# Centring a layer norm through its weights, and a layer's end in another order, in a decoder block on eight cores

## The chip, the cores and the metric

The kernel runs on all 8 cores of one Trainium2 chip, one program for all, each core with data of its own. The metric is the device time of the slowest core in microseconds (us), lower is better. The cores exchange nothing.

## What is computed

The input x is 16 sequences of 64 rows with 256 values; each has a context of 1601 rows with 192 values. Three layers are added to x, each behind a layer norm without weights:

```python
x = x + cross_attention(layernorm(x), ctx)   # 16 heads of 16: softmax(q k^T / 4) v, then proj_w, proj_b
x = x + self_attention(layernorm(x))         # kqv = x W_kqv^T; rotary q, k; rms norm; causal softmax; W_proj^T
x = x + ffn(layernorm(x))                    # h1 = x W1^T + b1;  h2 = h1 W2^T + b2   (no nonlinearity between)
```

A layer norm subtracts each row's mean and divides by its standard deviation. As h1 goes into h2 without a nonlinearity, W1 and W2 can be multiplied ahead of the data (`w12`), and so can W_proj with that product (`wp12`).

## The kernel before, in words

Each core has two sequences: its x is one tile of 128 rows (2 x 64) by 256 values, and its context two batches of 1601 keys. Every engine's instructions are written out by hand, with semaphores between them (`done[...]`).

**Cross attention, the first 85 us.** TensorE makes keys and values of a batch from the context, split in bf16 high and low parts (`ctx_hl`, made by ScalarE, VectorE and GpSimd). 24 copies of SBUF to SBUF for each batch (`stack_k`, SyncE queue) lay k's parts beneath one another in `k_flat`. For each batch, TensorE makes all scores once for their maxima (`a_unit`, L757, reduced by VectorE at L1053), then once more by key tiles (`b_tile`, L777), ScalarE takes exponentials (L580), and `pv_tile` (L794) sums values into `o_ps`. Two more rows of `k_flat` hold ones, laid there by two copies on SyncE's queue (L373, L375). The first batch's exponentials stand beside the second batch's maxima; those of the second batch (13 tiles) are the last long stretch. VectorE copies the sums out with `o_out` (L1074).

**Weights.** Behind the copies of keys SyncE's queue loads w1 and w2T in four pieces each, in turns, each behind the one before (L389, L392), then W_kqv^T in three, W_proj^T and W_proj. VectorE sums w1's rows (L1120), scales (L1122), subtracts the mean (L1124), sums b1 times w2T over eight tiles (`b12`, L1128 and seven of L1131) and splits w1 in bf16 high and low parts (L1136, L1138) over w2T's own room; only then comes `o_out(1)`. GpSimd splits w2T (L502, L504) and adds the halves of W_kqv^T (L509). `w12_part` (L840) multiplies 16 steps of three bf16 matmuls in pieces given by FILL, put where TensorE would wait.

**Self attention and the end.** TensorE turns the sums (L902), takes W_kqv's column means with a matrix of ones (L906), and VectorE subtracts them (L1152). x1 is made twice: turned (`x_turn`, from wp, attT and xb) as input of k, q, and in rows (`xproj`) for the norm. k and q come from the turned x1 without a norm, because their rms norm removes the scale; v comes later from a turned normalized copy (`normed`, L1014, `xnT`). VectorE rotates k and q, scales them, TensorE turns them (L936, L941). Then four groups j of heads, one behind another: a causal mask (L951) and four small products with 32 rows each (L956), a row maximum (L1215) and a shift (L1220) on VectorE, exponentials on ScalarE (L654), turned weights (L964), products with v laid out by blocks (`v_diag`, L981). VectorE scales y by the inverse sums (L1254), TensorE turns it (L825), ScalarE copies it to yT (L681), then yT times W_proj^T (`yproj`, L989), the sum x2 (L1261), its norm, and the end: (xT w12 + yT wp12) times rstd plus x2 and biases (L1269).

## Time and profile before

| | us |
|---|---|
| median of 3 runs | 123.05 (119.03 to 132.7) |
| the profiled execution | 121.07 |
| span of its slowest core (core 1) | 119.3 |
| around the span (launch, end) | 1.77 |
| spans of all cores | 113.9 to 119.3 |
| busy on core 1: TensorE, VectorE, ScalarE, GpSimd | 103.5, 83.2, 62.3, 39.4 |

The span runs from the first to the last instruction of one core. A row of a timeline has the start in us from the span's start, the duration in us, the engine (PE is TensorE, PEld its weight loads, DVE is VectorE, ACT is ScalarE, POOL is GpSimd, SPq is SyncE's queue), the line, the operation, out<-in and how many; in brackets the idle time ahead of it and what ended it. Names are the program's tensors: `within(...)` lays later tensors into the room of the early ones, so w1 stands as ctx_f, w12, wp12, y, yT and x2 as k_hi, w2_hl, qT and kTm as k_lo, w1_hl as w2T_sb, and sc and pT as ctx_hl. A matmul in fp32 stands in the trace as two instructions.

### The profile page before, as it was taken

The numbers are of one execution on the slowest core, as the hardware profiler recorded it, in microseconds if no ns is written. First come the engines' busy times: TensorE is split into PE (matmuls) and PEld (weight loads), VectorE is DVE, ScalarE is ACT, GpSimd is POOL, SyncE is SP. The second block draws the span as 40 slices with busy tenths as digits, with TensorE's granted clock in tenths as the row PEclk, the third lists the DMA queues.
The fourth block names the chain that finished last, engine by engine and source line by source line (L and its number), as shares of the span: only waits on it lengthen the run. The fifth ranks groups of instructions, "written<-read, shape, count | busy, mean of one in ns | idle before, by whom it ended". The sixth has DMA issues, their size and how long they took to land.

```text
span 119.3 us, 3652 instructions; the slowest of 8 cores (113.9 to 119.3 us)
## 1 busy us (share of the span) xinstructions
PE 103.5 (87%) x1570; PEld 74.6 (63%) x1570; DVE 83.2 (70%) x130; ACT 62.3 (52%) x98; POOL 39.4 (33%) x47
## 2 busy tenths in 40 slices
PE   6739989899798999989999979999435999999990
PEld 2214449785564668657775769978424698867970
DVE  0203997278989989766688907999995329967651
ACT  4235856683343344776655588989900022297310
POOL 8349958787650000200000000999100004400010
PEclk9976999999999999999999999999995589999999
DMA  4899948899972377673615464744000000000001
GB/s 94 161 290 299 300 128 131 219 223 267 200 185 50 70 162 166 162 163 90 175 36 162 107 138 136 171 115 157 0 5 0 0 0 0 0 5 0 0 0 44
DMA packets 9618, 13.75 MB, mean 115 GB/s; under 512 B 1380, under 2 KB 7652, under 8 KB 9602
## 3 DMA queue, kind: packets, MB, share of 16 engines
q1 hardware_dynamic: 9602, 13.52, 45.6%
q8 instruction: 12, 0.20, 0.8%
q14 instruction: 4, 0.03, 0.1%
HBM read 8.37 MB, written 0.13 MB: 71 GB/s over the span
## 4 chain that ended last, share of the span: by engine, by line
PE 41%; DVE 32%; issue 13%; ACT 5%; DMA 5%; POOL 1%; POOLq 1%; SPq 0%; DVEq 0%; ACTq 0%
DVE max_part L1053 8%; PE s_ps L757 6%; PE s_ps L741 6%; DMA ctx_f<-ctx 5%; PE o_ps L794 5%; PE s_ps L777 4%; PE s_ps L706 4%; DVE k_lo L1029 4%; DVE k_hi L1131 4%; DVE k_hi L1128 3%; PE o_ps L741 2%; DVE w2T_sb L1138 2%; DVE w_mean L1120 2%; DVE ctx_f L1124 2%; PE m_ps L741 2%
## 5 line engine op out<-in xcount | busy, mean ns | idle before, releaser
L1053 DVE TENSOR_REDUCE max_part<-s_ps 128x1 f32<-128x800 f32 (+1 forms) x32 | 30.5, 985 | 5.2 <-PE s_ps L757 5.2
L580 ACT ACTIVATE probs<-s_ps 128x1024 f32<-128x1024 f32 (+1 forms) x26 | 25.7, 1028 | 7.7 <-PE s_ps L777 7.4
L757 PE MATMUL s_ps<-k_flat,q_stack 96*128 96x512 bf16 x64 | 15.8, 334 | 1.8 <-DVE max_part L1053 1.5
L794 PE MATMUL o_ps<-probs,v_ones 128*32 128x64 f32 (+1 forms) x832 | 16.1, 222 | 0.6 <-ACT probs L580 0.4
L794 PEld LDWEIGHTS o_ps<-probs,v_ones 128*32 128x32 f32 (+1 forms) x832 | 12.7, 110 | 5.5 <-issue 4.0
L777 PE MATMUL s_ps<-q_stack,k_flat 98*128 98x128 bf16 (+1 forms) x208 | 15.1, 220 | 0.3 <-ACT q_stack L529 0.2
L777 PEld LDWEIGHTS s_ps<-q_stack,k_flat 98*128 98x128 bf16 (+1 forms) x208 | 11.8, 99 | 2.3 <-ACT q_stack L529 0.7
L415 POOL TENSOR_TENSOR rstd<-rstd,mhalf 128x1 f32<-128x1 f32 x3 | 2.2, 722 | 30.3 <-DVE rstd L1010 30.3
L502 POOL TENSOR_SCALAR k_lo<-w2T_sb 128x2048 bf16<-128x2048 f32 x1 | 1.9, 1897 | 25.5 <-DMA w2T_sb<-w2T 25.5
L706 PE MATMUL s_ps<-ctx_hl,wkv_hi 128*128 128x400 bf16 (+1 forms) x24 | 7.2, 373 | 2.8 <-ACT ctx_hl L529 2.6
L757 PEld LDWEIGHTS s_ps<-k_flat,q_stack 96*128 96x128 bf16 x64 | 5.2, 98 | 5.3 <-issue 2.8
L741 PE MATMUL s_ps<-wkv_hi,ctx_hl 128*128 128x256 bf16 x42 | 7.7, 273 | 0.0
L541 ACT ACTIVATE k_hi<-s_ps,small_sb 128x400 bf16<-128x400 f32 (+1 forms) x8 | 4.5, 594 | 4.0 <-PE s_ps L706 4.0
L529 ACT ACTIVATE v_ones<-s_ps 128x512 f32<-128x512 f32 x7 | 4.2, 598 | 4.5 <-PE s_ps L741 4.5
L504 POOL TENSOR_TENSOR k_lo<-w2T_sb,k_lo 128x2048 bf16<-128x2048 f32 x1 | 6.2, 6215 | 0.1
L1029 DVE SCALAR_TENSOR_TENSOR k_lo<-s_ps,small_sb,k_hi 128x400 bf16<-128x400 f32 (+1 forms) x8 | 4.9, 631 | 1.8 <-ACT k_hi L541 1.8
L706 PEld LDWEIGHTS s_ps<-ctx_hl,wkv_hi 128*128 128x128 bf16 x24 | 2.4, 106 | 5.7 <-issue 3.6
L840 PE MATMUL m_ps<-k_lo,w2T_sb 128*128 128x256 bf16 x24 | 3.8, 312 | 2.2 <-DVE w2T_sb L1138 2.2
L741 PE MATMUL s_ps<-wkv_lo,ctx_hl 128*128 128x256 bf16 x28 | 5.3, 272 | 0.0
L496 POOL TENSOR_TENSOR xb<-x_sb,xb 128x256 f32<-128x256 f32 x1 | 0.7, 726 | 13.7 <-DVE xb L1113 13.7
L858 PE MATMUL s_ps<-warm 128*128 128x512 bf16 x12 | 4.2, 518 | 1.2 <-DVE warm L1082 1.2
L1021 DVE TENSOR_TENSOR ctx_hl<-ctx_f,ctx_hl 64x400 bf16<-64x400 f32 (+1 forms) x2 | 2.1, 1066 | 4.3 <-ACT ctx_hl L529 4.3
(180 smaller groups left out, 211.6 us busy)
## 6 DMA issues: line engine op xcount, KB each, us to landing
ctx_f<-ctx SPq DMA_DIRECT2D x6, 400.0 KB, 6.0
...
ctx_f<-w SPq DMA_DIRECT2D x4, 256.0 KB, 4.0
w2T_sb<-w2T SPq DMA_DIRECT2D x4, 256.0 KB, 4.4
...
```

Of the source, the lines that this page charges most:

```text
L504: nc.gpsimd.tensor_tensor(w2_hl[:, 1, :, :], w2T_sb, w2_hl[:, 0, :, :], ALU.subtract).then_inc(done["w2_hl"], 1)
L529: return nc.scalar.activation(dst, src, ACT.Copy)
L541: nc.scalar.activation(k_hi[:, b, g, k0:k1], slot(("k", b, u))[2][:, 0:k1 - k0], ACT.Identity, bias=k_bias[:, g:g + 1]).then_inc(khi_done, 1)
L580: nc.scalar.activation(probs[0:rows, i % PROBS, :], bank[0:rows, :], ACT.Exp).then_inc(free[name], 1)
L706: mm = pe.matmul(bank[:, 0:k1 - k0], w[:, 0, wi, P * g:P * g + P], ctx_hl[:, b, at, k0:k1], start=start and m == 0, stop=stop and m == len ...
L741: mm = pe.matmul(bank[0:keys, C * j:C * j + C], ctx_hl[:, b, at, P * t:P * t + keys], w[:, 1, wi, :], start=(m == 0), stop=(m == len(TERMS ...
L757: mm = pe.matmul(bank[:, at:at + w], lhs, k_stack[0:STACK, b, pair, HALF * half + at:HALF * half + at + w], start=True, stop=True)
L777: mm = pe.matmul(bank[0:keys, P * pair:P * pair + P], k_stack[:, b, pair, P * t:P * t + keys], q_stack[:, b, pair, :, :].rearrange("r h n ...
L794: mm = pe.matmul(o_ps[32 * j:32 * j + 32, N * g:N * g + N], v_ones[0:keys, b, t, VW * h:VW * h + 32], probs[0:keys, i % PROBS, N * h:N * h ...
L1029: V.scalar_tensor_tensor(out=k_lo[:, b, g, k0:k1], in0=bank[:, 0:k1 - k0], scalar=k_bias[:, g:g + 1], in1=k_hi[:, b, g, k0:k1], op0=ALU.ad ...
L1053: V.tensor_reduce(max_part[:, pair, half:half + 1], bank[:, 0:HALF_KEYS[half]], AX.X, ALU.max).then_inc(free[name], 1)
L1131: V.scalar_tensor_tensor(out=b12_rows, in0=w2T_sb[:, o, :], scalar=b1_cols[:, o:o + 1], in1=b12_rows, op0=ALU.mult, op1=ALU.add).then_inc( ...
```

## The change

- **Centring.** The means of w1's and W_kqv's rows are no longer subtracted. In their place VectorE's new `middle` (a sum, then one scalar_tensor_tensor) centres xb, wp and W_proj^T along their 256 outputs (`xb_mid`, `wp_mid`, `wprojT_mid`), so that the turned x1 is centred as it is made. W_proj is not loaded any more: TensorE turns `wprojT_mid` four times and ScalarE copies it.
- **Split of w1** goes from VectorE (L1136, L1138) to GpSimd, behind `b12`. The first step of `b12` becomes a tensor_tensor with a broadcast.
- **Loads.** w2T's first piece goes ahead of the first key copies, its others between the two batches' copies; w1's four pieces stand between the second batch's copies, without waits on one another. The first of those copies also waits for the second batch's context splits. The copies of ones go from SyncE's queue to ScalarE's.
- **v** comes from the turned, centred x1 right behind q, scaled by rstd in the copies that lay out `v_diag`; the normed copy and its turn are gone.
- **Scores.** The masks are written first, then the 16 small products in the order sequence, then group j, over four PSUM banks; VectorE takes maxima and shifts over 512 columns, two groups at a time.
- **y** is made turned (`y_parts`, v_diag as weights); the inverse sums are laid out by rows, turned by TensorE, copied, and VectorE multiplies both (`yT`). The eight pieces of FILL are now six; `b12_sum` goes behind the last `pv_tile`, and `wp12_part(0)` ahead of the turned weights.

```diff
-FILL = (2, 3, 13, 14, 14, 15, 16, 16)
+FILL = (2, 3, 4, 11, 14, 16)
...
-    if _t == KT - 1:
-        PHASE_YZ.append(("b12",))
...
+            load_w2(0)
...
-            sp.wait_ge(fills, FILLS)
...
+            for i in range(1, W12_STEPS):
+                load_w2(i)
             keys_ready(1, STACK_K[0])
+            sp.wait_ge(lo_done[1], CHUNKS)
+            sp.wait_ge(rest_done[1], CHUNKS)
             for j in range(PAIRS // 2):
                 stack_k(1, 0, j)
+                part = slice(W12_TILES * j, W12_TILES * (j + 1))
+                sp.dma_start(w1_sb[:, part, :], w1[:, part, :]).then_inc(w1_in, 16)
...
-            sp.wait_ge(lo_done[1], CHUNKS)
...
-                sp.dma_start(w1_sb[:, part, :], w1[:, part, :]).then_inc(w1_in, 16)
...
-                sp.dma_start(w2T_sb[:, part, :], w2T[:, part, :]).then_inc(w2_in, 16)
+            sp.dma_start(wprojT_sb[:, :, :], wprojT).then_inc(wprojT_in, 16)
...
-            sp.wait_ge(wkqv_in[2], 16)
-            sp.dma_start(wproj_sb[:, :, :], wproj).then_inc(wproj_in, 16)
...
+            pool.wait_ge(done["w2_hl"], 2)
+            pool.wait_ge(w1_in, 16 * W12_STEPS)
+            pool.wait_ge(done["b12"], OT)
+            nc.gpsimd.tensor_scalar(w1_hl[:, 0, :, :], w1_sb, 1.0, 0.0, ALU.mult, ALU.add).then_inc(done["w1_hl"], 1)
+            pool.wait_ge(done["w1_hl"], 1)
+            nc.gpsimd.tensor_tensor(w1_hl[:, 1, :, :], w1_sb, w1_hl[:, 0, :, :], ALU.subtract
+                                    ).then_inc(done["w1_hl"], 1)
...
+            act.wait_ge(fills, FILLS)
...
+            act.dma_start(k_flat[STACK:STACKM, 0, S:].rearrange("r (a s) -> r a s", s=S),
+                          first_row.broadcast_to([2, PAIRS - 1, S])).then_inc(ones_in, 16)
+            act.dma_start(k_flat[STACK:STACKM, 1, :].rearrange("r (a s) -> r a s", s=S),
+                          first_row.broadcast_to([2, PAIRS, S])).then_inc(ones_in, 16)
...
+            act.wait_ge(done["wproj_ps"], 1)
+            copy(wproj_sb[:, :, :], k_turn.rearrange("p (k j) -> p k j", k=2)).then_inc(done["wproj"], 1)
...
+                    nc.scalar.activation(v_diag[N * par:N * par + N, b, :].rearrange("p (a e) -> p a e", e=32)[:, :, cols],
+                                         v_bank[N * b:N * b + N, :].rearrange("p (a e) -> p a e", e=32)[:, :, cols],
+                                         ACT.Copy, scale=rstd[N * b:N * b + N, 0:1]).then_inc(done["v_diag"], 1)
...
+            act.wait_ge(done["v_ps"], 1)
+            act.wait_ge(fills, FILLS + 2)
+            act.wait_ge(done["rstd1"], 1)
+            v_rows(0)
+            v_rows(1)
...
-            act.wait_ge(done["qT_ps"], 1)
-            copy(qT, two(o_turn)).then_inc(done["qT"], 1)
-            act.wait_ge(done["xnT_ps"], 1)
-            copy(xnT, two(xn_turn)).then_inc(done["xnT"], 1)
...
+            for kk in range(2):
+                act.wait_ge(done["w12_ps"], kk + 1)
+                copy(w12[:, kk, :], w12_ps[kk]).then_inc(done[f"w12_{kk}"], 1)
...
+            pe.wait_ge(free["S0"], SLOTS.used["S0"])
+            pe.wait_ge(free["S1"], SLOTS.used["S1"])
+            pe.wait_ge(done["mids"], 3)
+            for kc in range(2):
+                for kj in range(2):
+                    mm = pe.transpose(k_turn[:, C * kc + P * kj:C * kc + P * kj + P],
+                                      wprojT_mid[:, kj, P * kc:P * kc + P], ident)
+            mm.then_inc(done["wproj_ps"], 1)
+            b12_sum()
...
-            pe.wait_ge(done["kq_sum"], 1)
-            pe.matmul(k_turn, ones[:, :], kq_sum, start=True, stop=True).then_inc(done["kq_mean"], 1)
+            for g in range(2):
+                pe.matmul(x_turn[:, P * g:P * g + P], xb_mid[:, P * g:P * g + P], ident, start=(g == 0), stop=False,
+                          skip_group_check=True)
+            w12_part(FILL[0], FILL[1])
...
+            w12_part(FILL[1], FILL[2])
...
-            w12_part(FILL[1], FILL[2])
-
+            pe.wait_ge(wkqv_in[2], 16)
+            pe.wait_ge(done["ffn_b"], 1)
+            times(v_bank, xT, wkqv_sb, slice(2 * C, 3 * C), "v_ps")
+            w12_part(FILL[2], FILL[3])
...
-            turn2(xn_turn, xn, "xn1", "xnT_ps")
-            w12_part(FILL[2], FILL[3])
...
+            for j in range(2):
+                pe.matmul(scores(j), identb[:, :], causal_b[:, :], start=True, stop=False, skip_group_check=True)
+            w12_part(FILL[3], FILL[4])
+            pe.wait_ge(done["v_diag"], 2 * B)
+            pe.matmul(scores(3), identb[:, :], causal_b[:, :], start=True, stop=False, skip_group_check=True)
             pe.wait_ge(done["kTm"], 2)
...
+            pe.matmul(scores(2), identb[:, :], causal_b[:, :], start=True, stop=False, skip_group_check=True)
+            pe.wait_ge(done["qT"], 1)
+            for g in range(2):
+                for b in range(B):
+                    for j in range(4):
+                        mm = pe.matmul(scores(j)[N * b:N * b + N, P * g:P * g + P].rearrange("p (a k) -> p a k", a=2),
...
-            for j in range(4):
+                        if g and b:
+                            mm.then_inc(done["s_ps"], 1)
+            w12_part(FILL[4], FILL[5])
+            wp12_part(0)
...
+                        for j in (j0, j0 + 1):
+                            at = 32 * (4 * g + j)
+                            mm = pe.matmul(y_turn[32 * j:32 * j + 32, P * g + N * b:P * g + N * b + N],
+                                           v_diag[:, b, at:at + 32], pT[:, 2 * j + g, N * b:N * b + N],
+                                           start=True, stop=True, skip_group_check=True)
```

The end of the change, on TensorE and then VectorE:

```diff
-            wp12_part(0)
-            turn2(k_bank[0], y_sb, "y", "yT_ps")
+
+            p_turn(0)
+            p_turn(1)
             wp12_part(1)
+            p_turn(2)
+            p_turn(3)
+            y_parts(0)
+            pe.wait_ge(done["p_inv"], 2)
+            for g in range(2):
+                mm = pe.transpose(y_spread[:, P * g:P * g + P], inv_rows[:, P * g:P * g + P], ident)
+            mm.then_inc(done["inv_ps"], 1)
+            y_parts(2).then_inc(done["y_ps"], 1)
+            for kk in range(2):
...
-            V.tensor_reduce(w1_mean[:, :], w1_sb, AX.X, ALU.add).then_inc(done["w1_mid"], 1)
...
-            V.tensor_scalar(w1_mean[:, :], w1_mean[:, :], 1.0 / C, None, ALU.mult).then_inc(done["w1_mid"], 1)
...
-            V.tensor_tensor(w1_sb, w1_sb, w1_mean[:, :].rearrange("p (t o) -> p t o", o=1).broadcast_to([P, OT, C]),
-                            ALU.subtract).then_inc(done["w1_mid"], 1)
...
-            V.tensor_scalar(b12_rows, w2T_sb[:, 0, :], b1_cols[:, 0:1], None, ALU.mult).then_inc(done["b12"], 1)
+            V.tensor_tensor(b12_rows, w2T_sb[:, 0, :], b1_cols[:, 0:1].broadcast_to([P, C]), ALU.mult
...
-            V.tensor_copy(w1_hl[:, 0, :, :], w1_sb).then_inc(done["w1_hl"], 1)
...
-            V.tensor_tensor(w1_hl[:, 1, :, :], w1_sb, w1_hl[:, 0, :, :], ALU.subtract).then_inc(done["w1_hl"], 1)
+            def middle(dst, src, first, n):
+
+                V.tensor_reduce(means[:, first:first + n], src, AX.X, ALU.add).then_inc(mean_step, 1)
...
+                V.scalar_tensor_tensor(out=dst, in0=means[:, first:first + n].rearrange("p (k o) -> p k o", o=1)
+                                       .broadcast_to([P, n, C]), scalar=-1.0 / C, in1=src, op0=ALU.mult, op1=ALU.add
+                                       ).then_inc(done["mids"], 1)
...
+            dve.wait_ge(done["xb"], 1)
+            middle(xb_mid.rearrange("p (k c) -> p k c", k=1), xb[:, :].rearrange("p (k c) -> p k c", k=1), 0, 1)
+            middle(wp_mid, wp_sb[:, :, :], 1, 2)
+            dve.wait_ge(wprojT_in, 16)
+            middle(wprojT_mid, wprojT_sb[:, :, :], 3, 2)
             o_out(1)
...
+            dve.wait_ge(done["b12_ps"], 1)
+            V.tensor_tensor(ffn_b, v_bank, b2_row, ALU.add).then_inc(done["ffn_b"], 1)
...
+            def shift(half):
+                dve.wait_ge(done["maxed"], half + 1)
+                V.tensor_tensor(sc[:, 8 * half:8 * half + 8, :].rearrange("p (j h) k -> p j h k", j=2), scores(half),
+                                maxima(half).rearrange("p j (h o) -> p j h o", o=1).broadcast_to([P, 2, 4, N]),
+                                ALU.add).then_inc(done["shifted"], 1)
...
+            dve.wait_ge(done["p_turn"], 2)
+            V.tensor_copy(pT[:, 2:4, :].rearrange("p a m -> p (a m)"), p_turned[1]).then_inc(done["pT1"], 1)
+            weight_sums(2)
+            weight_sums(3)
+            dve.wait_ge(done["summed"], 4)
...
+            V.tensor_copy(inv_rows.rearrange("p (h d) -> p h d", d=HD),
+                          p_sum[:, :].rearrange("p (h o) -> p h o", o=1).broadcast_to([P, H, HD])
+                          ).then_inc(done["p_inv"], 1)
...
+            dve.wait_ge(done["inv_ps"], 1)
...
+            V.tensor_copy(y_inv, y_spread).then_inc(done["y_inv"], 1)
...
+            V.tensor_tensor(yT.rearrange("p k m -> p (k m)"), y_turn, y_inv, ALU.mult).then_inc(done["yT"], 1)
```

VectorE from the first `o_out` (L1074) to x1 (ctx_f is w1's room, k_hi that of b12_rows). Before:

```order
L1074 COPY o_sb<-o_ps 128x4x64
L1120 TENSOR_REDUCE w_mean<-ctx_f 128x8
L1122 TENSOR_SCALAR w_mean<-w_mean 128x8
L1124 TENSOR_TENSOR ctx_f<-ctx_f,w_mean 128x2048
L1128 TENSOR_SCALAR k_hi<-w2T_sb,small_sb 128x256
L1131 SCALAR_TENSOR_TENSOR k_hi<-w2T_sb,small_sb,k_hi 128x256 x7
L1136 CAST w2T_sb<-ctx_f 128x2048
L1138 TENSOR_TENSOR w2T_sb<-ctx_f,w2T_sb 128x2048
L1074 COPY o_sb<-o_ps 128x4x64
L1143 RECIPROCAL o_inv<-s_ps 128x16
L1145 TENSOR_TENSOR att<-s_ps,o_inv 128x256
L1152 SCALAR_TENSOR_TENSOR wkqv_sb<-s_ps,wkqv_sb 128x512 x2
```

And now, where `o_out` is L1085:

```order
L1085 COPY o_sb<-o_ps 128x4x64
L1131 TENSOR_TENSOR k_hi<-w2T_sb,small_sb 128x256
L1135 SCALAR_TENSOR_TENSOR k_hi<-w2T_sb,small_sb,k_hi 128x256 x7
L1140 TENSOR_REDUCE means<-xb 128x1
L1142 SCALAR_TENSOR_TENSOR ctx_f<-means,xb 128x256
L1140 TENSOR_REDUCE means<-wp_sb 128x2
L1142 SCALAR_TENSOR_TENSOR ctx_f<-means,wp_sb 128x512
L1140 TENSOR_REDUCE means<-wprojT_sb 128x2
L1142 SCALAR_TENSOR_TENSOR ctx_hl<-means,wprojT_sb 128x512
L1085 COPY o_sb<-o_ps 128x4x64
L1154 TENSOR_TENSOR k_hi<-s_ps,rows_sb 128x256
L1158 RECIPROCAL o_inv<-s_ps 128x16
L1160 TENSOR_TENSOR att<-s_ps,o_inv 128x256
```

Ahead of the second `o_out` six instructions of 2048 columns or on w1's means are gone, and six of at most 512 columns have come; `ffn_b` (k_hi from s_ps and rows_sb) stands right behind it, and W_kqv's two are gone from behind att.

TensorE from the turns of k (L936) to the first turn of weights (L964); the pair of L951 and L956 comes four times. Before:

```order
L936 MATMUL s_ps<-const_sb,k_wide 128x128 x4
L941 MATMUL s_ps<-const_sb,ctx_hl 128x128 x2
L825 MATMUL s_ps<-const_sb,xn 128x128 x2
L840 MATMUL o_ps<-k_lo,w2T_sb 128x256 x3
L951 MATMUL s_ps<-causal_b,identb 128x256
L956 MATMUL s_ps<-k_lo 64x128 x4
L951 MATMUL s_ps<-causal_b,identb 128x256
L956 MATMUL s_ps<-k_lo 64x128 x4
```

And now, where L957 are the small products and L833 is `w12_part`, up to the turned weights (L983):

```order
L932 MATMUL s_ps<-const_sb,k_wide 128x128 x4
L937 MATMUL s_ps<-const_sb,ctx_hl 128x128 x2
L947 MATMUL s_ps<-causal_b,identb 128x256 x2
L833 MATMUL o_ps<-k_lo,w2T_sb 128x256 x9
L950 MATMUL s_ps<-causal_b,identb 128x256
L952 MATMUL s_ps<-causal_b,identb 128x256
L957 MATMUL s_ps<-k_lo 64x128 x16
L833 MATMUL o_ps<-k_lo,w2T_sb 128x256 x6
L844 MATMUL m_ps<-k_hi,wproj_sb 128x256 x2
L983 MATMUL s_ps<-const_sb,ctx_hl 128x128 x4
```

The turn of xn is gone, nine matmuls of `w12_part` stand ahead of the small products where three stood, and six more and half of wp12 (L844) stand ahead of the first turned weights.

VectorE from the shifts to x2. Before:

```order
L1220 TENSOR_TENSOR ctx_hl<-s_ps,row_max 128x256 x2
L1235 COPY ctx_hl<-s_ps 128x256
L1241 TENSOR_REDUCE p_sum<-ctx_hl 128x2x2x2
L1235 COPY ctx_hl<-s_ps 128x256
L1241 TENSOR_REDUCE p_sum<-ctx_hl 128x2x2x2
L1250 RECIPROCAL p_sum<-p_sum 128x16
L1254 TENSOR_TENSOR k_hi<-s_ps,p_sum 128x256
L1258 COPY k_hi<-m_ps 128x256
L1261 TENSOR_TENSOR k_hi<-s_ps,x 128x256
```

And now, where the shift is L1232:

```order
L1232 TENSOR_TENSOR ctx_hl<-s_ps,row_max 128x512
L1244 TENSOR_REDUCE p_sum<-ctx_hl 128x2x2 x2
L1251 COPY ctx_hl<-s_ps 128x256
L1244 TENSOR_REDUCE p_sum<-ctx_hl 128x2x2 x2
L1255 RECIPROCAL p_sum<-p_sum 128x16
L1257 COPY ctx_hl<-p_sum 128x256
L1261 COPY k_hi<-m_ps 128x256
L1263 COPY k_hi<-s_ps 128x256
L1266 TENSOR_TENSOR k_hi<-s_ps,k_hi 128x256
L1269 TENSOR_TENSOR k_hi<-s_ps,x 128x256
```

Between the last shift and x2 stood seven instructions; now there are ten (the two rows that end in x2 are two sums each), the last of which scales the turned y.

## Rows read from the trace of the kernel before

**Rows 1.** Cores: span in us, granted clock of TensorE.
```profile
core 1: 119.3 us, clock 0.957
...
core 6: 113.9 us, clock 1.000
```

**Rows 2.** Chain that ended last, core 1: start us, us, what.
```profile
65.13 2.83 DVE max_part L1053 x3
...
88.50 2.30 DVE w2T_sb L1138
```

**Rows 3.** Timeline of core 1, 83 to 98 us: start us, us, engine, line.
```profile
83.03 1.95 ACT L580 ACTIVATE probs<-s_ps 128x1024 f32<-128x1024 f32 x2 [0.20 <-PE o_ps L794]
...
88.06 0.65 PE L794 MATMUL o_ps<-probs,v_ones 65*32 65x64 f32 x32
...
90.71 0.42 DVE L1074 COPY o_sb<-o_ps 128x256 f32<-128x256 f32 x1
...
92.17 1.06 PE L902 MATMUL s_ps<-const_sb,o_sb 128*128 128x128 f32 x4
...
97.53 0.39 ACT L529 ACTIVATE xT<-s_ps 128x256 f32<-128x256 f32 x1 [1.74 <-PE s_ps L919]
```

**Rows 4.** Timeline of core 6, 87 to 93 us.
```profile
87.62 0.42 DVE L1074 COPY o_sb<-o_ps 128x256 f32<-128x256 f32 x1
...
92.15 0.38 ACT L529 ACTIVATE xT<-s_ps 128x256 f32<-128x256 f32 x1 [1.31 <-PE s_ps L919]
```

**Rows 5.** Window of core 1: stretch, us, then busy us (x) of PE, PEld, DVE, ACT, POOL, PEclk.
```profile
91.00:96.00 5.00, 5.00 (x18) 3.45 (x19) 1.83 (x5) 0.38 (x1) 0.00 (x0) 0.50 0.00 0
```

**Rows 6.** Timeline of core 1, VectorE and GpSimd, 76 to 83 us.
```profile
76.27 2.29 DVE L1124 TENSOR_TENSOR ctx_f<-ctx_f,w_mean 128x2048 f32<-128x2048 f32 x1
76.29 6.21 POOL L504 TENSOR_TENSOR k_lo<-w2T_sb,k_lo 128x2048 bf16<-128x2048 f32 x1
...
78.47 4.18 DVE L1128 TENSOR_SCALAR k_hi<-w2T_sb,small_sb 128x256 f32<-128x256 f32 x1
```

**Rows 7.** Timeline of core 6, VectorE alone, then GpSimd alone.
```profile
80.13 0.34 DVE L1128 TENSOR_SCALAR k_hi<-w2T_sb,small_sb 128x256 f32<-128x256 f32 x1
80.51 3.61 DVE L1131 SCALAR_TENSOR_TENSOR k_hi<-w2T_sb,small_sb,k_hi 128x256 f32<-128x256 f32 x7
...
70.73 1.90 POOL L502 TENSOR_SCALAR k_lo<-w2T_sb 128x2048 bf16<-128x2048 f32 x1 [22.13 <-DMA w2T_sb<-w2T]
72.71 4.11 POOL L504 TENSOR_TENSOR k_lo<-w2T_sb,k_lo 128x2048 bf16<-128x2048 f32 x1
```

**Rows 8.** Timeline of core 1, 101 to 109 us.
```profile
101.56 1.80 PE L840 MATMUL o_ps<-k_lo,w2T_sb 128*128 128x256 bf16 x15
...
103.16 0.42 PEld L936 LDWEIGHTS s_ps<-const_sb,k_wide 128*128 128x128 f32 x4
...
104.62 0.65 PE L956 MATMUL s_ps<-k_lo 32*64 32x128 f32 x8
...
105.33 0.42 DVE L1215 TENSOR_REDUCE row_max<-s_ps 128x4 f32<-128x256 f32 x1 [0.90 <-PE s_ps L956]
...
108.06 0.75 DVE L1220 TENSOR_TENSOR ctx_hl<-s_ps,row_max 128x256 f32<-128x256 f32 x2
```

**Rows 9.** Timeline of core 1, 109 to 115 us.
```profile
109.50 0.68 DVE L1241 TENSOR_REDUCE p_sum<-ctx_hl 128x8 f32<-128x512 f32 x1
...
113.46 1.03 PE L830 MATMUL s_ps<-wprojT_sb,k_hi 128*128 128x256 f32 x4
...
114.53 0.42 DVE L1261 TENSOR_TENSOR k_hi<-s_ps,x 128x256 f32<-128x256 f32 x1 [1.52 <-PE s_ps L830]
```

**Rows 10.** DMA issues by line: KB each, median us to landing.
```profile
w2T_sb<-w2T SPq DMA_DIRECT2D x4, 256.0 KB, 4.4
```

**Rows 11.** SyncE queue of core 1: the first copy of ones, the second batch's last copy.
```profile
34.42 0.72 SPq L373 DMA_DIRECT2D k_flat<-k_flat  x1
...
55.06 0.59 SPq L347 DMA_DIRECT2D k_flat<-k_hi  x1
```

213 lines of the change are left out of this document (67 added, 146 removed).

## The prediction

> **What bounds the kernel now.** First the spans of the cores: core 1 took 119.3 us at a mean granted clock of 0.957, core 6 did the same work in 113.9 us at full clock [rows 1]. Then the chain that ended last: between the second batch's last exponential and the end of the cross attention it runs through VectorE alone, and its last link there is w1's low half, from 88.50 to 90.80 [rows 2]. The timeline shows what waited. ScalarE's last exponential ended at 84.98 (83.03 + 1.95); the last products with values ran only at 88.06, behind the b12 product that stood ahead of them, and `o_out(1)` came at 90.71, when VectorE had done w1 [rows 3]. So VectorE held the path 5.7 us past the last exponential. TensorE idled meanwhile and was then granted 0.50 (1.2 GHz) from 91 to 96 us [rows 5]. That cost more: from `o_out(1)` to xT took 6.82 us on core 1 (90.71 to 97.53), 4.53 on core 6 (87.62 to 92.15) [rows 3, 4], thus 2.29 us for the clock. The other 3.09 us between these cores come from VectorE against GpSimd: on core 1 b12's first step took 4.18 us, on core 6 0.34 [rows 6, 7]. Behind xT come VectorE's rotations, then the heads' scores one group at a time, and a tail of short steps [rows 8, 9].
>
> **The second o_out.** VectorE loses w1's mean and split. What it has now, from the end of the first `o_out` at 72.7 (the second ones of core 1): b12's first step 0.45 and seven more 3.61 [rows 7], to 76.8; then three sums and three centrings. I price 256 columns at 0.42 [rows 8] and 512 at 0.68 [rows 9]; the six are about 3.6 with gaps, to 80.5. GpSimd starts w1's split at 76.8: 1.90 and 4.11 [rows 7].
>
> These two meet. On core 1 GpSimd's subtraction took 6.21 beside VectorE's two-operand subtraction of 2.29, which had started 0.02 earlier, against 4.11 alone on core 6; the excess 2.10 is nearly all of the 2.29. VectorE's b12 step began at 78.47 and ended at 82.65, GpSimd at 82.50 [rows 6, 7]. So each waits for the other's whole instruction. The Trainium skill (SBUF — State Buffer, "SBUF: two separate sides") says the pair of ports that VectorE and GpSimd share is locked for a whole instruction, also by a VectorE operation with two inputs in SBUF when GpSimd reads SBUF; by that the new centrings wait behind w1's split, by a pool of bandwidth they would end at 80.5. By that, the trace agrees.
>
> With the waits that the rows show: first sum to 77.2, its centring waits until GpSimd's 78.7 and ends at 79.2; GpSimd subtracts 79.2 to 83.4; the sum of wp to 79.9, its centring waits to 83.4 and ends at 84.1; W_proj^T's sum 84.8, centring 85.5. The last products with values follow the exponential at once, to 84.98 + 0.02 + 0.65 = 85.65 [rows 3]. So `o_out(1)` comes at 85.7 against 90.71: 5.0 us. The cover is thin, 0.2 us.
>
> **From o_out to xT.** TensorE has in front of the turned sums four turns of W_proj^T (0.42 as L936's four), the b12 product (half of the 1.03 of two such, 0.5), six matmuls of w12 at 1.80/15 = 0.12, 0.7 [rows 8, 9]: 1.6 from 85.65, so the turns start near 87.3, 1.6 behind `o_out` where on core 1 it was 92.17 - 90.71 = 1.46 at half clock. On core 6 I take the stretch of 4.53, add 0.7 for the queue in front (about 0.9 had hidden there) and take off 0.25 for W_kqv's means and w12 steps that no longer stand before attT's use: 5.0. Then xT comes at 90.7 against 97.53 on core 1 (gain 6.8) and 92.15 on core 6 (gain 1.45).
>
> **From xT to the turned k.** 5.63 us before (97.53 to 103.16) [rows 3, 8], set by VectorE's rotations. TensorE's filling there gains v (0.9) and loses nine matmuls of w12 (1.1): nothing. ScalarE's four v copies fit between the root and kTm. Nothing taken.
>
> **Scores.** Before, 2.17 us from the first turn of k to the first maximum, and 5.65 (to 108.81) to the last shift [rows 8]. Now the turns of k and q (0.7), two masks (0.2), nine matmuls of w12 (1.1), two masks (0.2) and 16 products at once, then 0.15. The old kernel did four products (eight instructions) in 0.65, 0.08 each; none of its rows has four groups of rows at once. Bounds: 32 instructions one by one 2.6; four side by side 0.65. I take 0.9, since the products with values, which go to four column groups, take 0.65 for 32 instructions of half the columns [rows 3]. First maximum: 3.25 behind k, 1.1 later than now; maxima and shifts of 512 columns 4 x 0.72 = 2.9 where 3.48 stood: 0.6 back. Net loss 0.5. The Trainium skill (TensorEngine Tiling (Array Packing), "Key Properties") has it that different tiles load weights and multiply in parallel; the sum by it takes the lower end, 0.3 us less, and no row here shows it.
>
> **The tail.** Last shift to x2: 5.72 before (108.81 to 114.53). Now nine instructions of 256 columns at 0.45, a reciprocal 0.28, then yproj 1.03 and 0.15: 5.5, a gain of 0.2. VectorE alone sets this; the turned weights, the products and the turn of the inverse sums lie beside it. The end is unchanged.
>
> **Queues.** The two copies of ones move to ScalarE behind q_stack: 2 x 0.72 [rows 11], of which idle time takes 1.1: 0.3 lost. SyncE gives seven loads (the eighth goes into its idle time) and loses two copies ahead of the second batch's last copy; at 0.6 each that copy goes out 3 us later, at 58.7, lands near 62, and its maxima run around 65 [rows 2, 11]. Nothing.
>
> **Sum.** Core 1: -6.8 + 0.5 - 0.2 + 0.3 = -6.2, span 113.1, with 1.77 around it 114.9 against the profiled 121.07. Core 6: 113.9 - 1.45 + 0.6 = 113.1, the same: cores should come together. The median of the runs shown lies 1.98 above the profiled execution; the forecast goes 0.4 above the sum, 115.3. A measurement of this kernel tells about 2% from no change.
>
> **Rivals.**
> - *The products don't overlap*: 2.6 for 0.9, +1.7: 117.0. For it: no row with four groups of rows. Against: the four go to four banks.
> - *VectorE and GpSimd miss each other*: if the subtraction starts ahead of the first centring, or meets one as on core 1, the centrings end 1 to 2 us past 85.65, W_proj^T's turns wait, and the clock falls as in rows 5: 1.2 + 2.3 (half of it likely): 117.7. Against: the order above fits by 0.2.
> - *The clock dips elsewhere*: on a core or die, as core 1's 2.3 us, in the tail where TensorE waits for VectorE: 117.6. For it: the tail's pauses grow. Against: core 6 kept full clock throughout, its own tail included [rows 1].
> - *Slower: the loads hold up the key copies.* A load of 256 KB took 4.4 us to land [rows 10]. Seven of them ahead of the second batch's last copy are 31 us of queue if they go one at a time; half of that beside other work leaves 15, less some 4 of slack: +11 on the sum, 126. It turns slower than before from 10 us of delay. Against: loads and copies run on the same engines at once elsewhere, and only 2 MB are added.
>
> **How the numbers follow.** Forecast 0.56 (own range 113.4 to 116.3), no overlap 0.13, missed meeting 0.12, clock 0.12, slower 0.07. Low end 112.9: the sum with 0.65 for the products, and a dip less; high end 119.6 takes the three middle rivals with one of them doubled. Faster by over 2%: the forecast, no overlap and half of the next two, 0.81; within 2%: the other half, 0.12; slower 0.07.
>
> **What would show it.** Right: `o_out(1)` within 1 us of the last exponential on every core; L1122's and L1128's long rows gone; clock 1.0 from 85 to 96; xT near 90.7; the 16 products (L957) under 1.2 us; last shift to x2 near 5.5; spans within 2 us of one another. Wrong: `mids` or w1's low half ending past 86 with TensorE idle; maxima of the second batch waiting for `k_flat`; the products over 2 us; a stall at x1 or yT that the sum lacks.

## The result, and the profile after

The changed kernel took 117.84 us, the median of six executions (115.42 to 120.56), beside 120.5 us of the kernel before in as many (119.03 to 132.7). The ratio is 0.965, with a 95% interval from 0.961 to 0.969: faster. The ratio leaves out executions more than 1.5% above their kernel's quickest; of the changed kernel that leaves 116.28, 116.41 and 115.42. The forecast was 115.3, its range 112.9 to 119.6.

The profiled execution took 119.27. Its spans, from the view of the cores (where [rows 1] had 119.3 and 113.9):

```profile
core 0: 113.2 us, clock 0.995
...
core 2: 114.9 us, clock 1.000
core 3: 117.5 us, clock 0.968
...
core 6: 111.7 us, clock 0.985
```

Seven cores ended within 3.2 us of one another and around the forecast sum of 113.1. One did not, and the kernel's time is that of its slowest core. So the reading has two halves: the late stretch, which went as worked out, and core 3 and core 2.

**The late stretch**, the timeline of core 0 (start us, us, engine, line), to be held against [rows 3, 4]:

```profile
80.64 3.89 DVE L1142 SCALAR_TENSOR_TENSOR ctx_f<-means,wp_sb 128x512 f32<-128x512 f32 x1
83.47 1.95 ACT L574 ACTIVATE probs<-s_ps 128x1024 f32<-128x1024 f32 x2
...
85.17 0.69 DVE L1142 SCALAR_TENSOR_TENSOR ctx_hl<-means,wprojT_sb 128x512 f32<-128x512 f32 x1
...
85.99 0.65 PE L789 MATMUL o_ps<-probs,v_ones 65*32 65x64 f32 x31 [0.28 <-issue]
...
86.70 0.42 DVE L1085 COPY o_sb<-o_ps 128x256 f32<-128x256 f32 x1 [0.84 <-PE o_ps L789]
...
91.73 0.38 ACT L523 ACTIVATE xT<-s_ps 128x256 f32<-128x256 f32 x1 [1.25 <-PE s_ps L914]
```

VectorE's centrings wait for GpSimd's subtraction (3.89 us for what takes 0.69 alone, the row of 85.17) and end at 85.86, just ahead of the last products. `o_out(1)` follows the last exponential (85.42) by 1.28, where core 1 before needed 5.73; on the eight cores 1.28 to 1.62 against 2.32 to 5.73 before. From `o_out(1)` to xT it is 5.03 on every core, where before it was 4.24 to 6.82.

**Scores and tail**, the same core, beside [rows 8, 9]:

```profile
97.37 0.66 PE L932 MATMUL s_ps<-const_sb,k_wide 128*128 128x128 f32 x4
...
99.59 0.69 PE L957 MATMUL s_ps<-k_lo 32*64 32x128 f32 x32
...
100.38 0.69 DVE L1228 TENSOR_REDUCE row_max<-s_ps 128x8 f32<-128x512 f32 x1 [1.68 <-PE s_ps L957]
...
102.43 0.69 DVE L1232 TENSOR_TENSOR ctx_hl<-s_ps,row_max 128x512 f32<-128x512 f32 x1
...
108.39 0.42 DVE L1269 TENSOR_TENSOR k_hi<-s_ps,x 128x256 f32<-128x256 f32 x1 [1.42 <-PE s_ps L823]
```

All 32 product instructions take 0.69 us. First maximum 3.01 us behind k, the last shift (102.43 + 0.69) 2.74 later, x2 5.27 behind that.

**Core 3**: GpSimd and VectorE of that core, then TensorE, then its windows (stretch, us, busy us and count of PE, PEld, DVE, ACT, POOL, then PEclk, the busy share of the core's DMA engines, which can come out a little over 1, and their GB/s):

```profile
66.95 4.07 POOL L496 TENSOR_TENSOR k_lo<-w2T_sb,k_lo 128x2048 bf16<-128x2048 f32 x1
```

```profile
68.18 2.89 DVE L1078 TENSOR_TENSOR max_hl<-neg_max 128x8 bf16<-128x8 f32 x1
```

```profile
71.36 0.65 PE L761 MATMUL m_ps<-identb,max_hl 128*98 128x128 bf16 x8 [2.80 <-DVE max_hl L1080]
```

```profile
70.00:74.00 4.00, 2.64 (x54) 2.35 (x55) 1.27 (x2) 1.93 (x2) 1.02 (x1) 0.79 0.00 0
74.00:78.00 4.00, 4.00 (x61) 3.52 (x58) 2.31 (x6) 2.65 (x4) 0.00 (x0) 0.50 0.01 4
```

Here `max_split(1)` writes eight columns in 2.89 us. On core 0 the same instruction took 0.20 at 69.25, and GpSimd's low half of w2T had ended at 68.52, 0.7 us earlier. On core 3 GpSimd started late and was still at work. TensorE waited 2.80 us for the maxima's rows and then ran at 0.50 (1.2 GHz) from 74 to 78. From the start of max_hl to the last exponential core 3 took 21.2 us, core 0 16.2.

**Core 2** shows another loss, in the timeline of TensorE:

```profile
57.09 0.31 PE L789 MATMUL o_ps<-probs,v_ones 128*32 128x64 f32 x7
59.05 0.55 PE L789 MATMUL o_ps<-probs,v_ones 128*32 128x64 f32 x25 [1.65 <-issue]
```

Between the 7th and 8th of 32 products TensorE pauses for 1.65 us and waits for nothing that the profile shows. The pause stands at the same instruction on cores 1, 4 and 5 (0.39, 0.94, 0.96). From the first batch's `max_split` to the second's (its max_hl) it took 22.58 us on core 2 and 21.2 to 21.7 on those three, against 20.57 or 20.58 on three of the four cores without it; before, it took 20.57 to 21.25.

### The profile page after: what moved, and what is told of

Same layout as the page of the kernel before. It is cut to its first block, busy times and chain, and to the rows that moved or that the text cites. A ratio compares the mean times of both kernels' runs of the same rounds, so it can differ in the third digit from the quotient of the medians.

```text
span 117.5 us, 3646 instructions; the slowest of 8 cores (111.7 to 117.5 us)
## 1 busy us (share of the span) xinstructions
PE 101.3 (86%) x1570; PEld 73.4 (62%) x1570; DVE 78.8 (67%) x128; ACT 62.7 (53%) x97; POOL 42.1 (36%) x48
## 4 chain that ended last, share of the span: by engine, by line
SPq 39%; PE 21%; issue 16%; DMA 10%; DVE 8%; ACT 2%; POOL 1%; POOLq 0%; DVEq 0%
SPq L353 29%; PE s_ps L772 8%; PE o_ps L789 8%; DMA ctx_f<-ctx 7%; DMA k_flat<-k_hi 3%; DVE max_hl L1078 2%; SPq L386 2%; SPq L374 2%; SPq L330 2%; SPq L373 1%; SPq L341 1%; SPq L337 1%; DVE k_lo L1040 1%; PE s_ps L914 1%; ACT probs L574 1%
## 5 line engine op out<-in xcount | busy, mean ns | idle before, releaser
L789 PE MATMUL o_ps<-probs,v_ones 128*32 128x64 f32 (+1 forms) x832 | 17.3, 233 | 0.7 <-issue 0.6
L789 PEld LDWEIGHTS o_ps<-probs,v_ones 128*32 128x32 f32 (+1 forms) x832 | 13.8, 117 | 5.4 <-issue 4.5
L772 PE MATMUL s_ps<-q_stack,k_flat 98*128 98x128 bf16 (+1 forms) x208 | 16.7, 234 | 0.2 <-ACT q_stack L523 0.2
L772 PEld LDWEIGHTS s_ps<-q_stack,k_flat 98*128 98x128 bf16 (+1 forms) x208 | 13.3, 106 | 2.3 <-ACT q_stack L523 0.5
L701 PE MATMUL s_ps<-ctx_hl,wkv_hi 128*128 128x400 bf16 (+1 forms) x24 | 6.5, 333 | 2.1 <-DVE k_lo L1040 1.2
L1085 DVE COPY o_sb<-o_ps 128x256 f32<-128x256 f32 x2 | 0.8, 424 | 7.1 <-PE o_ps L789 7.1
L501 POOL TENSOR_SCALAR w2T_sb<-ctx_f 128x2048 bf16<-128x2048 f32 x1 | 1.9, 1897 | 9.1 <-DVE k_hi L1135 9.1
L523 ACT ACTIVATE ctx_hl<-ctx_f 128x400 bf16<-128x400 f32 (+2 forms) x4 | 2.8, 705 | 4.4 <-DMA ctx_f<-ctx 4.4
```

The source lines that it names most:

```text
L523: return nc.scalar.activation(dst, src, ACT.Copy)
L701: mm = pe.matmul(bank[:, 0:k1 - k0], w[:, 0, wi, P * g:P * g + P], ctx_hl[:, b, at, k0:k1], start=start and m == 0, stop=stop and m == len ...
L772: mm = pe.matmul(bank[0:keys, P * pair:P * pair + P], k_stack[:, b, pair, P * t:P * t + keys], q_stack[:, b, pair, :, :].rearrange("r h n ...
L789: mm = pe.matmul(o_ps[32 * j:32 * j + 32, N * g:N * g + N], v_ones[0:keys, b, t, VW * h:VW * h + 32], probs[0:keys, i % PROBS, N * h:N * h ...
```

## The experiments

All are edits of the changed kernel but for the eighth. Stage lengths below are from the eight cores of each profile; they repeat from core to core to 0.01 us where nothing collides, so they tell apart what the whole time, the latest of eight cores, cannot.

**e1: the changed kernel again.**

> The changed kernel once more, as the measure for the three beside it. Theory (GpSimd's low half of w2T, 4.1 us, ends less than 1 us ahead of VectorE's max_hl of the second batch, and on a core whose key copies come late it starts first and VectorE stands 2.7 to 2.9 us): in the profile most cores end at 111.5 to 114 us; a core that is late shows max_hl at 2.5 us or more and a clock below 0.97, and an execution over 118 us has such a core. Rival (the late core is a clock matter alone): a late core shows max_hl at 0.20 us. Time 115.4 to 120.6, ratio near 0.965.

116.23 us (115.78 to 118.49), ratio 0.976 [0.968, 0.985]. In the profile max_hl took 0.84 us on core 0 and 0.20 elsewhere; the slowest core, 5, had a pause of 0.95 at the place of core 2's and a start 1.4 us late. On core 0 GpSimd's low half of w2T ended at 69.06 and max_hl at 69.11. The interval of this second measurement reaches 0.985, so by itself it does not show a gain of over 2%. Two executions, 117.95 and 118.49, had a slowest core with a clock of 0.964 to 0.966; they were not traced.

**e2: w2T split early**, in room that the first batch's context leaves; the shifted scores and turned weights go to `k_lo` in exchange:

```diff
-        w2_hl = within("k_lo", OT * C)...
+        w2_hl = within("ctx_hl", OT * C)...
...
-            for j in range(PAIRS // 2):
-                stack_ready(pool, 1, 0, j)
-                stack_ready(pool, 1, 1, j)
+            pool.wait_ge(v_done, len(V_UNITS))
```

> w2T's halves lie in the first batch's context tile and are split near 50 to 56 us, beside VectorE's maxima, which read PSUM. Theory (collision with max_hl makes the late core): max_hl is 0.20 us on all eight cores, spans lie within 2.5 us of one another, the slowest core gives 115 to 115.8 us, and the executions near 120 us of the changed kernel are gone. Rival (clock alone): the same share of executions near 119 to 120 us as the changed kernel has. Second rival (GpSimd slows the maxima or the key splits when it runs beside them): the maxima's 0.99 us grow and the second batch's max_hl comes later than 69 us, +1 us or more.

117.39 us (115.06 to 118.94), ratio 0.972 [0.953, 0.991]. max_hl is 0.20 on all cores and the maxima keep their 0.99, so the collision is gone and the second rival falls. But core 3 took 117.2 us at 0.966 all the same. Its TensorE and windows:

```profile
56.08 0.31 PE L787 MATMUL o_ps<-probs,v_ones 128*32 128x64 f32 x7
58.84 0.90 PE L787 MATMUL o_ps<-probs,v_ones 128*32 128x64 f32 x25 [2.45 <-issue]
```

```profile
54.00:57.00 3.00, 2.39 (x57) 1.47 (x55) 2.02 (x3) 2.05 (x2) 0.39 (x1) 1.00 1.06 196
57.00:60.00 3.00, 1.16 (x29) 0.98 (x29) 0.18 (x1) 0.00 (x0) 0.00 (x0) 0.66 1.02 223
60.00:63.00 3.00, 3.00 (x48) 2.18 (x47) 0.99 (x1) 1.02 (x1) 0.00 (x0) 0.50 0.61 151
```

The same place, 2.45 us, and behind it the clock at 0.50 up to 63 us and beyond: the stretch between the `max_split`s took 25.87, 5.3 more than without. My theory that the collision alone makes a core late fell here: a late core has two possible makers.

**e3: the scores ahead of nine w12 matmuls.** ScalarE's copy of w12's second half (`w12_copy(1)`, a name for what stood in a loop) goes behind two exponentials.

```diff
-FILL = (2, 3, 4, 11, 14, 16)
+FILL = (2, 3, 4, 11, 11, 16)
...
             exp_heads(0)
             exp_heads(1)
+            w12_copy(1)
             turned(0)
...
             w12_part(FILL[4], FILL[5])
-            wp12_part(0)
...
             p_turn(0)
             p_turn(1)
+            wp12_part(0)
             wp12_part(1)
```

> The nine matmuls of w12 that stand between the turns of q and the products go behind the products; the copy of w12's second half goes behind the second exponential and wp12's products behind the second turn of weights. Theory (those nine hold the products up by 0.85 us and nothing else is late): first maximum 2.1 to 2.3 us behind the first turn of k, where the changed kernel has 3.02, last shift to x2 at most 5.4, the whole 0.7 to 0.9 us less (114.5). Rival (w12 comes late instead: yproj or the final product waits): the stretch from the last shift to x2, or to the output, grows by 0.5 us or more and nothing is gained.

117.49 us (114.62 to 118.36), ratio 0.967 [0.950, 0.984]. The first maximum comes 2.19 us behind k on every core: 0.83 gained, as expected. From the last shift to x2 it took 5.72, 0.45 lost, since wp12's two products now hold up the third and fourth turns of weights. Net 0.38, against 0.7 to 0.9 expected: both ideas were half right.

**e4: the scores in step undone.** Products group by group (`for j` outermost), four maxima and four shifts of 256 columns.

> Undoes the scores in step alone: products, maxima, shifts group by group in the old order, with 256 columns each. Theory (the step as a whole is worth nothing: 3.02 + 2.74 us in the changed kernel against 2.17 + 3.48 before, but the nine w12 matmuls stand ahead of both): first maximum 2.6 to 2.8 us behind k, last shift 3.5 us later, together 6.1 to 6.3 against 5.76: 0.4 to 0.5 us slower. Rival (products in step gain through TensorE alone, each group's eight instructions take 0.65 us): 32 products take 2.6 us, together over 6.6. Rival (in step costs time): together under 5.7.

116.01 us (114.42 to 125.78), ratio 0.972 [0.959, 0.985]. First maximum 2.93 behind k (3.02 in step), last shift 3.00 later (2.74): 5.93 against 5.76. The step is worth 0.17 us, less than expected. Group by group the 32 instructions took 0.73 us (core 0), hardly more than the 0.69 in step, so the order of the products is not what counts; the 0.26 of VectorE's fewer, wider instructions is the gain. What did shorten the products shows beside the kernel before (core 1, then e4, core 0):

```profile
105.42 0.65 PE L956 MATMUL s_ps<-k_lo 32*64 32x128 f32 x8
...
107.02 0.65 PE L956 MATMUL s_ps<-k_lo 32*64 32x128 f32 x8
```

```profile
98.31 0.27 PE L952 MATMUL s_ps<-causal_b,identb 128*128 128x256 bf16 x1
98.52 0.73 PE L957 MATMUL s_ps<-k_lo 32*64 32x128 f32 x32
```

Before, with a mask ahead of each group, the same products took 3.05 us (104.62 [rows 8] to 107.67); in e4 they go by group too, but behind all the masks, and take 0.73. From the first maximum to the last shift that is 3.48 before, 3.00 in e4. The masks' place is the likely cause; no run moves the masks alone.

**e5: the collision on every core.** GpSimd's low half of w2T waits for the last product of the maxima.

```diff
             pool.wait_ge(done["w2_hl"], 1)
+            pool.wait_ge(a_done, 2 * len(A_UNITS))
             nc.gpsimd.tensor_tensor(w2_hl[:, 1, :, :], ...
```

> GpSimd's low half of w2T waits for the last product that the second batch's maxima need, so it starts about 1 us ahead of VectorE's max_hl on every core. Theory (each waits for the other's whole instruction): max_hl takes 2.8 to 3.3 us on all eight cores, TensorE waits near 3 us, its clock is half for some us behind that, and the time is 119 to 120.5 us, +3.5 to +4.5 on the fast executions of the changed kernel. Rival (the late core of the changed kernel was late for another reason and VectorE waits only when a transfer is also late): max_hl stays 0.20 on most cores and the time stays at 115.5 to 116.5.

122.06 us (121.21 to 124.99), beside 120.71 for the kernel before on that chip: more than expected. Core 0, GpSimd, VectorE, TensorE:

```profile
67.11 4.07 POOL L497 TENSOR_TENSOR k_lo<-w2T_sb,k_lo 128x2048 bf16<-128x2048 f32 x1 [0.97 <-PE s_ps L753]
68.30 2.93 DVE L1079 TENSOR_TENSOR max_hl<-neg_max 128x8 bf16<-128x8 f32 x1
...
71.52 0.65 PE L762 MATMUL m_ps<-identb,max_hl 128*98 128x128 bf16 x8 [2.84 <-DVE max_hl L1081]
```

67.11 + 4.07 = 71.18, and VectorE ends at 71.23. All eight cores show 2.93 or 2.94. From 75 to 79 core 0 was granted 0.50. From max_hl to the last exponential it took 21.3 us (median) against 16.16: the collision costs 5 us, 2.7 of waiting and the rest at the low clock. Cores 1 and 7, the slowest, had pauses of 2.41 and 2.67 at core 2's place besides. The Trainium skill (SBUF — State Buffer, "SBUF: two separate sides") has the pair of ports locked for the whole instruction of whichever starts first; by that, even an instruction of eight columns waits out a GpSimd one of 2048. The trace agrees, 2.93 us for 0.20.

**e6: TensorE's stream 32 instructions longer**, by sixteen matmuls of 64 columns among the warming ones.

> Sixteen more matmuls of 64 columns among the warming ones, so TensorE's instruction stream is 32 instructions longer ahead of everything. Theory (the pause of 0.3 to 0.6 us behind the first of the last 32 products with values is the fetching of instructions, which comes at a fixed place of the stream): the pause moves 16 matmuls earlier, into the 64 that end at 85.4, and the last products run 32 in one piece; the time changes by less than 0.5 us since the pause still stands ahead of the end. Rival (it is the wait for the last exponential, or a bank): the pause stays behind the first of the 32.

116.95 us (114.75 to 119.31), ratio 0.958 [0.948, 0.968]. Both pauses moved. Core 3:

```profile
56.04 0.51 PE L772 MATMUL s_ps<-q_stack,k_flat 98*128 98x128 bf16 x6 [0.61 <-issue]
...
85.23 0.88 PE L789 MATMUL o_ps<-probs,v_ones 128*32 128x64 f32 x47 [0.72 <-issue]
```

The late one stands ahead of 47 matmuls where 31 stood: 16 earlier, on all eight cores. The early one moved by 15 (6 + 2 + 7) on the two cores that show it. So the pauses belong to places of the instruction stream, not to data, and the rival falls. The reading is that TensorE waits for its next instructions, which come over the DMA engines too; the page of the changed kernel counts them among the queues (packets, MB, share):

```profile
q8 instruction: 12, 0.20, 0.8%
```

The traces bear this out in two ways. First, the places: count TensorE's matmuls from the start, and all 137 pauses of 0.2 us or more with no releaser among the score and value products (48 to 92 us, all cores of the fourteen traces) stand ahead of the 456th, 583rd, 710th, 964th, 1092nd, 1220th or 1348th, or one further. These places are 127 or 128 matmuls apart, or twice that, and with the weight loads 128 matmuls are 256 instructions. In e6 too they are the 457th and the 1348th. Second, the packets of queue 8, 16 KB each: in every one of the 137, TensorE goes on 1.20 to 1.66 us (median 1.40) after such a packet has ended; the cores of the changed kernel and of e7 that do not stop at the 456th matmul start it 1.66 to 2.97 after the packet. On core 2 of the changed kernel TensorE passed the place before, the 328th matmul, at 52.67; the packet ran only from 56.11 to 57.47, and the stopped matmul started at 59.05. On core 0, with no pause, the packet started 1.09 us behind that place instead of 3.44.

This run has the collision of core 3 once more: on core 7, its slowest, GpSimd's low half ended at 70.68 and max_hl, 1.62 us long, at 70.73.

**e7: the loads undone.** w2T and w1 behind all key copies, each waiting for the one before, and the ones on SyncE; GpSimd's work stays.

> Undoes the loads alone: w1 and w2T behind the key copies, one after the other, and the ones on SyncE. GpSimd's splits and everything behind them stay as in the changed kernel. Theory (the early loads make the second batch's key copies land later, 4.0 us instead of 3.0, and shift its maxima by 0 to 2 us): from the first batch's max_hl to the second's 20.6 us on all cores where the changed kernel had 20.6 to 22.6, the second max_hl 0.5 to 1 us earlier; but w2T lands near 70, so GpSimd's split of it ends near 77 and w1's near 84 to 86, and the centrings come behind: o_out(1) 1 to 4 us later. Rival (loads cost nothing): the second max_hl comes at the same time.

121.82 us (120.02 to 123.05), ratio 1.014 [1.006, 1.023]. Both halves of the theory held. The stretch between the `max_split`s is 20.57 or 20.58 on seven cores (20.75 on one), with no pause near 57. The windows of core 2 in the changed kernel, and then in this one, give the reason (last two columns):

```profile
50.00:54.00 4.00, 3.54 (x64) 2.27 (x62) 2.76 (x3) 2.84 (x5) 0.00 (x0) 1.00 1.08 223
54.00:58.00 4.00, 3.40 (x93) 2.27 (x92) 2.79 (x3) 2.90 (x3) 0.00 (x0) 1.00 1.06 202
```

```profile
50.00:54.00 4.00, 3.68 (x94) 2.50 (x91) 2.58 (x4) 2.86 (x4) 0.00 (x0) 1.00 0.66 154
54.00:58.00 4.00, 4.00 (x110) 2.81 (x110) 2.53 (x4) 2.63 (x4) 0.00 (x0) 1.00 0.62 146
```

With the DMA engines full, the place pauses; with a third of their time free (0.66, 0.62), it does not. The changed kernel's own cores divide in the same way: those that pause there, 1, 2, 4 and 5, had a share of 1.06 to 1.08 from 50 to 54, the others 0.63 to 0.99. What the load delays is the start of the instruction packet: 2.23 to 3.44 us behind the place before on the four that pause, 0.91 to 1.17 on the other four, 0.54 to 1.33 on all eight here, and 4.21 on e2's core 3.

The pause at the 1348th matmul, behind the first of the last 32 products, is of another kind. Here it took 0.39 on core 2 with a share of 0.02 (82 to 86). The packet started 0.94 behind the place before, took 0.95, and TensorE went on 1.38 later, 3.27 in all, where its 128 small matmuls last 2.88. So this pause is there with the engines idle.

But w2T lands so late that GpSimd's split of it meets VectorE's seven b12 steps (core 0):

```profile
74.70 4.14 POOL L505 TENSOR_TENSOR k_lo<-w2T_sb,k_lo 128x2048 bf16<-128x2048 f32 x1
```

```profile
72.90 8.84 DVE L1138 SCALAR_TENSOR_TENSOR k_hi<-w2T_sb,small_sb,k_hi 128x256 f32<-128x256 f32 x7
```

8.84 us for what took 3.61 [rows 7]. `o_out(1)` comes 2.3 to 4.5 us behind the last exponential, the clock falls, xT is 5.4 to 7.9 behind it. Without its early loads the change is worth less than nothing.

**e8: the kernel before, with GpSimd splitting w1** behind w2T; VectorE neither centres nor splits it. W1's mean is left out of the computation.

> The kernel before with one thing of the change: GpSimd splits w1 behind w2T, and VectorE neither centres nor splits it (w1's mean is left out, so the kernel computes something else). Theory (VectorE's w1 work and what the waiting does to the clock is the largest part of the gain): o_out(1) within 1.7 us of the last exponential on every core, xT 4.5 to 5 us behind it at full clock, the time 116.5 to 118 against 119 to 120.2. Rival (the b12 product and the last products hold o_out anyway, and GpSimd's sum for W_kqv comes late now, behind w1's split near 85, and holds the products of k): xT to the turned k grows, or the time stays over 118.5.

117.7 us (116.85 to 118.41), ratio 0.977 [0.971, 0.984], inside the expectation. `o_out(1)` came 1.96 to 2.51 us behind the last exponential, more than the 1.7 expected, since TensorE's pause falls just ahead of the b12 product and thus of the last products (core 4):

```profile
87.90 0.59 PE L822 MATMUL m_ps<-k_hi,ones 128*128 128x256 f32 x2 [1.02 <-issue]
```

From there to xT it took 4.24 us on five cores and at most 4.65. The rival, a late sum for W_kqv, did not show: xT to k stays 5.63.

**e9: w1's loads behind the last key copy.**

> The four loads of w1 go out behind the second batch's last key copy instead of between its first ones; nothing else moves. The runs so far: in the changed kernel TensorE pauses for 0 to 2.7 us at one fixed place of its stream, behind the 7th of 32 products with values near 57 us, waiting for nothing that the profile shows; with all loads behind the key copies (the run before) that place shows no pause and the stretch from the first max_hl to the second is 20.6 us on every core. Theory (TensorE's next instructions come late because w1's 1 MB is on its way in that time): no pause over 0.4 us near 57 us, the stretch 20.6 on all eight cores, the second max_hl at 67.9 to 68.5; GpSimd's split of w2T, which waits for the key copies, ends 1 to 2 us earlier too, near 66, so max_hl is 0.20 everywhere and the slowest core gives 114.8 to 115.6 us. Rival (the pause comes from the key copies themselves or from w2T's loads): it stays, 0.4 to 2 us on three to five cores. Second rival: it moves to a later place of the stream, behind the w1 loads.

117.08 us (115.34 to 118.12), ratio 0.976 [0.968, 0.983]. No pause at the old place on any core, but the second rival is what happened, on core 4:

```profile
68.49 0.64 PE L790 MATMUL o_ps<-probs,v_ones 128*32 128x64 f32 x29 [1.54 <-issue]
```

Now the loads fill the engines from 62 to 66 (share 0.80 there, 0.61 in the changed kernel's core 0), and later places pay: on core 4 the 710th matmul, on cores 2 and 6 the 583rd (0.63, 0.38). The slowest core, 5, was late for a reason of its own: its first `max_split` ended at 51.4, the others' near 48.

**e10: e9 and the early split of e2 together.**

> The run before (w1's loads behind the key copies) and GpSimd's split of w2T at 48 to 55 us. Theory (these two are all that makes a core of the changed kernel late): spans of all cores within 2 us, max_hl 0.20 everywhere, every execution at 114.5 to 115.6 us, none over 117. Rival (there is a third cause, for instance when the cores start or the clock): executions over 117 us stay, with a late core whose two places show nothing.

116.85 us (115.95 to 118.2), ratio 0.980 [0.974, 0.987]. max_hl 0.20 everywhere, the stretch 20.57 to 21.09, yet the theory falls: on five cores the pause stands near 67 us (0.27 to 0.81) and the time is no better.

**e11: all three**, with wp12's second product behind yproj.

> Both edits of the loads and of the split, and the scores ahead of w12's nine matmuls, now with wp12's second product behind yproj and xT's product with w12 ahead of the turned sums. Theory: first maximum 2.19 us behind k as in the earlier run, last shift to x2 5.1 to 5.3 (5.72 there), so 0.8 to 0.9 us less than the changed kernel's stretch of 11.03 from k to x2, and 113.7 to 114.7 us. Rival (wp12's second product behind yproj is late for the output): from x2 to the end of y_out over 2.7 us, where 2.61 stands, and the gain is half.

117.03 us (116.61 to 118.11), ratio 0.986 [0.980, 0.991]. First maximum 2.19 behind k; last shift to x2 5.57, not 5.1 to 5.3; x2 to the end of y_out 3.05 where 2.61 stands, since the final product waits for that wp12 copy. From k to the end this is 13.55 us against 13.64: the rival was right. TensorE's pauses near 67 us cost up to 1.9 on five cores besides.

**e12: the tail undone.** y in rows, scaled, then turned and copied by ScalarE.

> Undoes the tail alone: y in rows, scaled by the inverse sums, turned and copied by ScalarE, in place of the turned y and the turned sums. Theory (VectorE's sums set the tail, and scaling in rows adds a turn and a copy behind them): last shift to x2 5.27 + 0.3 to 0.5 = 5.6 to 5.8 us, the time 0.3 to 0.5 longer. Rival (the turned sums cost as much as they save): 5.2 to 5.3 us, no difference.

117.61 us (115.29 to 119.48), ratio 0.973 [0.964, 0.982]. Last shift to x2 5.54 us on all cores, against 5.27: the turned sums are worth 0.27, a little under the expectation.

But for e5 and e7, none of these versions can be told from the changed kernel by its whole time: each interval overlaps that of at least one of its two measurements, [0.961, 0.969] and [0.968, 0.985] (e10 and e11 that of the second alone). e3 is the one with a shorter path on every core, by 0.38 us.

## Why the prediction was right, and where it was off

The time lies within the stated range, but 117.84 is outside the forecast's own narrower one (113.4 to 116.3) and nearer to two rivals, the missed meeting (117.7) and the clock dip (117.6). The path of a core was worked out well; what makes one core of eight late was not. Of the signs named, the products, the tail and the gone rows of w1 came; `o_out(1)` within 1 us and spans within 2 us did not.

*The second o_out*: right in cause, off in size. The order forecast for GpSimd and VectorE from [rows 6, 7] came true to 0.4 us on core 0: centrings to end at 85.5, ended at 85.86. But `o_out(1)` was to come 0.7 behind the exponential and came 1.3 to 1.6 behind it. The missed term is TensorE's pause behind the first of the last 32 products, 0.3 to 0.6 us, which e6 moved by moving the stream. It was there to be read before: core 6's trace had 0.51 and 0.56 with no releaser. e8 gives the share of w1's work leaving VectorE: 2.3% by itself. The whole gained 3.5% and 2.4% in its two measurements, and 4.2% in e6, which differs by sixteen short matmuls and ran beside e8. So it is somewhat more than half of the gain, or most of it; e8 has no centring at all, so the new centrings' cost is not in it.

*From o_out to xT*: 5.0 forecast, 5.03 measured. *xT to the turned k*: 5.63, as forecast.

*Scores*: net loss 0.5 forecast; measured 3.02 + 2.74 = 5.76 against 5.65, a loss of 0.1. Both terms were sized too high, the products (0.9, measured 0.69) and the shifts (2.9, 2.74). The price of 0.08 for one instruction was read off a row that also holds the end of its last instruction: the eight of [rows 8] start within 0.39 us, and the last one lasts 0.27. The rival that the products don't overlap falls with the 0.69. That is near the lower end, to which the Trainium skill (TensorEngine Tiling (Array Packing), "Key Properties") pointed with tiles that load and multiply in parallel; the trace agrees, with 32 instructions of 0.27 to 0.32 us each in 0.69. But e4, group by group, took 0.73: going round the groups is not what bought it.

*The tail*: 5.5 forecast, 5.27 measured; e12 gives 0.27 to this edit.

*Queues*: "Nothing" was the step that failed. The loads did not hold up the key copies by 10 us, as the slower rival had it, but they are not free: 0 to 2.0 us in the profiled execution, by way of TensorE's instructions (e6, e7, e9), and up to 5.3 where the clock fell behind the pause (e2). The first `max_split` ended some 0.45 us later (median of cores) than before, about the 0.3 given; how much of it is scatter stays open. In return the pause at the 1092nd matmul, near 78 us before on six cores (0.20 to 0.95), is gone, since no load runs there any more (share 0.40 to 0.63 from 75 to 79 before, at most 0.04 after); in e7, with the loads back, five cores have it again (0.40 to 0.95). From max_hl to the last exponential the median fell from 16.82 to 16.16.

*The missed meeting*: the rival's kind was right and its place wrong. I looked for GpSimd against VectorE only at the centrings, and there the order held. The meeting that was missed is w2T's low half against max_hl, 20 us earlier, with a margin of 0.7 us on core 0 and none on core 3. Core 1 had 0.29 for max_hl; the other profiles but e5's had up to 1.62 (e6). e5 prices the full collision at 5 us.

*Sum*: 113.1 per core, and the median core of each of twelve executions (the first six and e1's) took 112.2 to 113.6. "Cores should come together" is what failed: the slowest took 113.6 to 118.8. The result lies 2.5 us above the forecast for that reason, not for a term of the path.

Left open: which of the two makers stood behind the late cores of the untraced executions, and what sets the scatter of the start (the first `max_split` ended anywhere from 46.2 to 51.4 us).
